# Causal attention: masked exponentials cleared on GpSimd, and transfers and norm work cut into pieces

**Profile.** One profiled execution on the slowest core, in us unless ns is written; L12 is line 12 of the kernel. 1 busy time (PEld: TensorE's weight loads), 2 busy tenths in 40 slices (PEclk: granted clock), 3 DMA queues, 4 the chain that ended last, 5 costly groups with the idle time before them and its releaser, 6 DMA issues. The chain is left out here.

```text
span 7191.3 us, 112814 instructions
## 1 busy us (share of the span) xinstructions
PE 6393.3 (89%) x32836; PEld 2893.1 (40%) x32836; DVE 5636.5 (78%) x8275; ACT 4051.2 (56%) x6177; POOL 3124.1 (43%) x2234
## 2 busy tenths in 40 slices
PE   7888888888888888887898989889898998999999
PEld 3334444444444444444333334333333333333333
DVE  3338999999999999996878777777777784666766
ACT  4446666666666666663365656555555666545454
POOL 2118888888888888886212020211111100111111
PEclk9988999999999999998799999999999999999999
DMA  7515555556555555554110110101010100000000
GB/s 112 82 38 202 204 200 192 204 195 205 196 200 195 200 192 203 196 200 124 27 24 10 23 20 18 21 12 25 9 25 8 24 4 17 18 18 18 18 20 14
DMA packets 383790, 667.35 MB, mean 93 GB/s; under 512 B 251890, under 2 KB 261818, under 8 KB 383002
## 3 DMA queue, kind: packets, MB, share of 16 engines
q1 hardware_dynamic: 375442, 642.85, 28.7%
q0 software_dynamic: 3840, 12.85, 1.1%
q10 hardware_dynamic: 3912, 4.59, 0.3%
HBM read 591.41 MB, written 38.85 MB: 88 GB/s over the span
## 5 line engine op out<-in xcount | busy, mean ns | idle before, releaser
L1666 ACT ACTIVATE at_E<-at_ST 128x512 f32<-128x512 f32 (+3 forms) x2944 | 1414.8, 550 | 1086.6 <-PE at_ST L1500 691.4
L1793 DVE TENSOR_REDUCE at_pm<-at_MX 128x1 f32<-128x512 f32 (+3 forms) x2912 | 1683.5, 623 | 368.1 <-PE at_MX L1476 244.6
L1027 POOL TENSOR_TENSOR mb_hc<-mb_hs,mb_cs 128x785 f32<-128x785 f32 x1024 | 1745.6, 1715 | 377.7 <-DVE mb_hs L962 346.0
L726 PE MATMUL mb_PY<-mb_hc,mb_ident 128*128 128x512 f32 (+1 forms) x4096 | 1526.0, 509 | 0.0
L962 DVE TENSOR_TENSOR_SCAN mb_hs<-mb_dA,mb_carry,mb_PB 128x785 f32<-128x785 f32 x576 | 1065.7, 1850 | 90.6 <-DVE mb_PB L946 30.5
L1476 PE MATMUL at_MX<-at_KS,at_QS 96*128 96x512 bf16 (+3 forms) x2912 | 1063.8, 372 | 71.8 <-DVE at_pm L1793 53.8
L1500 PE MATMUL at_ST<-at_QS,at_KS 98*128 98x512 bf16 (+3 forms) x3488 | 945.4, 331 | 85.1 <-DMA at_QS<-at_m 71.2
L726 PEld LDWEIGHTS mb_PY<-mb_hc,mb_ident 128*128 128x128 f32 x4096 | 759.3, 197 | 627.8 <-issue 521.1
L946 DVE TENSOR_TENSOR mb_PB<-mb_du,mb_PB 128x785 f32<-128x785 f32 x768 | 738.4, 961 | 81.4 <-PE mb_PB L713 69.7
L1519 PE MATMUL at_PO<-at_E,at_V 128*32 128x512 f32 (+3 forms) x6976 | 716.4, 498 | 14.3 <-ACT at_O L1673 14.1
L2009 POOL TENSOR_TENSOR at_Y<-at_O,at_rec 128x512 f32<-128x512 f32 (+1 forms) x56 | 64.6, 1153 | 1484.4 <-DVE at_rec L1807 1484.4
(11 more groups left out here) (296 smaller groups left out, 8284.2 us busy)
## 6 DMA issues: line engine op xcount, KB each, us to landing
mb_cs<-scratch_bc_rows SPq DMA_DIRECT2D x512, 785.0 KB, 4.2
mb_bs<-scratch_bc_rows SPq DMA_DIRECT2D x256, 392.5 KB, 4.0
tok_img<-in_x_dram SPq DMA_DIRECT2D x16, 784.0 KB, 14.1
at_QS<-at_parts SPq DMA_DIRECT2D x192, 52.0 KB, 2.2
at_QS<-at_parts SPq DMA_DIRECT2D x192, 48.0 KB, 2.1
mo_x<-scratch_x SPq DMA_DIRECT2D x50, 128.0 KB, 2.4
mo_h<-scratch_h SPq DMA_DIRECT2D x50, 128.0 KB, 2.5
mb_G<-scratch_g_rows SPq DMA_DIRECT2D x32, 197.2 KB, 5.4
```

Source lines behind the costliest of these rows:

```text
L726: mm = pe.matmul(PY[:, lo:hi], ident[:], hc[n % KB][:, lo:hi], start=False, stop=n == S - 1, skip_group_check=True)
L1027: pool.tensor_tensor(hc[n % KB][:], hs[n % KB][:], cs[:, n % KB, :], ALU.mult).then_inc(hc_r, 1)
L1666: act.activation(E[(SOFF[j] + e) % 4][:, hh, a:z], ST[ring(par, 2 * (SOFF[j] + e) + hh, 2 * NSI)][:, a:z], ACT.Exp, scale=SC).then_inc(e_r, 1)
L1793: dve.tensor_reduce(pm[:, i % 4, h, c:c + 1], MX[ring(par, TOFF[j] + n, NTI)][:, 0:w], AX.X, ALU.max).then_inc(mx_r, 1)
```

**Old kernel.**

| what | value |
|---|---|
| median of 3 runs | 7196.84 us (7195.9 to 7203.32) |
| profiled execution | 7193.1 us, span 7191.3 us |
| PE busy | 6393.3 us (89%) |
| DVE busy | 5636.5 us (78%) |
| ACT busy | 4051.2 us (56%) |
| POOL busy | 3124.1 us (43%) |
| 3900 to 4325 us, in the attention | PE 374.78, DVE 325.77, ACT 241.68, POOL 72.16 us of 425 |

**Computes.**

```python
h = _rmsnorm(x, ln1_w)
q = (h @ wq.T)...; k = (h @ wk.T)...; v = (h @ wv.T)...
q = q * cos + _rotate_half(q) * sin
k = k * cos + _rotate_half(k) * sin
scores = jnp.einsum('bhtd,bhsd->bhts', q, k) / jnp.sqrt(jnp.float32(HD))
causal = jnp.tril(jnp.ones((Tx, Tx), dtype=bool))
scores = jnp.where(causal[None, None], scores, jnp.float32(-1e+30))
att = jax.nn.softmax(scores, axis=-1)
y = jnp.einsum('bhts,bhsd->bhtd', att, v)...
x = x + y @ wo.T
```

**Change tried.** The matmuls with `mask_k` go, and `mask_k` with them. In the diagonal steps GpSimd instead clears the masked 128 columns of both heads in `E` after the exponentials, with one `affine_select` behind a one-column multiply, and the product with `V` waits on a semaphore of its own. The 72 stack transfers of the next image, before in two bursts of 36, are issued in twelve pieces of six, and later. The norm is made in three pieces at other steps, and the steps of the transposes, projections and values move. `LEAD`, the number of maxima tiles made ahead of an image, goes from 96 to 104.

```diff
-    LEAD = 96
+    LEAD = 104
-    LN0, TR0, V0 = 2, 32, 91
+    MOMENT_AT, SQUARE_AT, NORM_AT = (8, 19), 13, (9, 24, 33)
+    TR0, V0 = 42, 99
-    QK0 = [44, 48, 59, 63, 67, 76, 80]
+    QK0 = [59, 63, 67, 75, 79, 91, 95]
+    STACK0 = (QK0[3] + 8, QK0[6] + 8)
...
-                                if s == QK0[3] + 8:
-                                    stack(b + 1, 1 - par, 0)
-                                if s == QK0[6] + 8:
-                                    stack(b + 1, 1 - par, 1)
+                                for half in range(2):
+                                    for a in range(6):
+                                        if s == STACK0[half] + (3, 2)[half] * a:
+                                            stack(b + 1, 1 - par, half, a)
...
                         mm = pe.matmul(dst, KS[par][:, kv, k * P:k * P + P], QS[par][:, h, a:a + w],
-                                       start=True, stop=not diag)
-                        if diag:
-                            mm = pe.matmul(dst_bank[:, dd:dd + P], identb[:], mask_k[:], start=False, stop=True)
+                                       start=True, stop=True)
...
-                    pe.wait_ge(e_r, b * (2 * NSI) + 2 * (SOFF[j] + e + 2) + 4)
+                    crossed = crossings(j, e + 1)
+                    if crossed > crossings(j, e - 1):
+                        pe.wait_ge(masked, b * 2 * NB + crossed + 1)
+                    else:
+                        pe.wait_ge(e_r, b * (2 * NSI) + 2 * (SOFF[j] + e + 2) + 4)
...
-                    pool.wait_ge(n_dve, gb * 2 + n + 1 + 2)
+                    if n < 2:
+                        pool.wait_ge(n_dve, gb * 2 + n + 1 + 2)
...
+                    if n == 2:
                         pool.wait_ge(n_pool, c + 8)
                         pool.tensor_tensor(stt[:, 6, :], stt[:, 7, :], half_neg[:], ALU.pow).then_inc(n_pool, 1)
...
+                def clear_future(b, j, e):
+
+                    g = b * NSI + (SOFF[j] + e)
+                    a = crossing(j, e)
+                    rows = E[(SOFF[j] + e) % 4][:, :, a:a + P]
+                    pool.wait_ge(masked, b * 2 * NB + crossings(j, e))
+                    pool.wait_ge(e_r, 2 * g + 2 + 4)
+                    pool.tensor_tensor(pad[:], half_neg[:, 0:1], half_neg[:, 0:1], ALU.mult)
+                    pool.affine_select(rows, rows, [[0, 2], [1, P]], ALU.is_ge, zero, base=0, channel_multiplier=-1).then_inc(masked, 1)
...
+                            if crossing(j, e) is not None:
+                                clear_future(b, j, e)
```

**After the run.** Run time went down by 2.2%.

The changed kernel takes 7040.62 us (7024.85 to 7045.97, four runs) beside 7200.08 us for the kernel before (7195.9 to 7204.64): a ratio of 0.9775, 95% interval 0.9757 to 0.9793, so 159.5 us less. The predicted time was 7048 us. The profiled execution took 7044.02 us, its span is 7042.3 us.

A forecast was written before the change was run, and what follows sets the result against it. TensorE was taken to pace the attention stage, VectorE close behind. Gains of 71 + 59 + 48 = 178 us, less 30 us taken off, led from 7200.08 us before to a forecast of 7048 us, range 7005 to 7110 us.

The forecast's parts named there:

- Cutting up the burst of 36 transfers: SyncE's queue in attention: burst moved to step 83, in pieces of six, ends TensorE's wait for the maxima, 71 us.
- Cutting up the norm of the next image on GpSimd: GpSimd in attention: norm pieces at steps 9, 24, 33 clear the division's way, seven times 8.4, about 59 us.
- Removing 800 mask matmuls at 0.06 us each: TensorE in attention: priced by pitch to the next matmul, not by 172.8 us busy, 800 cost 48 us.
- The cost of a select: GpSimd, diagonal steps: 400 selects of 256 elements, each with a small multiply; a select about 0.7 us, which fits.
- The other way that was named: GpSimd paces 400 diagonal steps if select with multiply takes 2.5 us: adds 400 us, about 7420 us; slower given 0.06.
- 30 us taken off for VectorE and for products delayed by the clearing: Attention: VectorE takes back some of the 178 us gain and clearing delays a few products; 30 us off.

The follow-up runs named there:

- the schedule alone: The changed kernel with the mask matmuls put back and the selects taken out, keeping new step numbers and transfers and norm in pieces: 7040.37 us, ratio 0.978.

**Why the total was right and two of its terms were not.**

The forecast was 7048 us, 7005 to 7110, and 7040.62 us came. The main cause of the gain is the schedule, not the select: the new step numbers with the mask matmuls kept took 7040.37 us, the same as the whole change, against 7199.17 us for the kernel before. What went are two waits of TensorE, each behind a long run of work in the queue of another engine, and with the second wait some time at the slow clock. Cutting up the first run of work was worth 64 us, cutting up the second on top of that 91 us, together 155 of the 159 us.

- **Cutting up the burst of 36 transfers that stack the next image's queries and keys, put at 71 us: right.** With this alone the kernel took 7135.25 us, 64 us less. TensorE's wait for the row maxima went from 71.2 us to none in its list of waits. The maxima were two transfers of 4 KB behind 36 stack transfers that SyncE issued at 0.65 us each. No slow clock was saved here: TensorE's idle time fell by 75 us, and the time lost to the clock was 63 us where it had been 55. Why not is open, as the granted clock was 0.50 behind this wait too.
- **Cutting up the norm of the next image on GpSimd, put at 59 us: the mechanism right, the size too small.** With this norm put back into one chain in the new schedule the kernel took 7131.52 us, 91 us more than without. TensorE's wait for the division of the attention's output, which stood behind the chain, went back from 14.6 to 70.1 us, 56 us, as forecast. The term left out the clock: after 8.34 us of waiting TensorE ran at a granted clock of 0.50, its 1.2 GHz level, and a 512-column matmul took 0.43 us to the next instead of 0.22. Over the attention, the chain in one piece shows 53 us more idle time of TensorE and about 35 us more lost to the clock, together 88 of the 91 us.
- **Removing 800 mask matmuls at 0.06 us each, put at 48 us: wrong.** The step that failed was to take the pitch of a matmul, the distance to the next one's start, as time on the path. The full change and the same schedule with mask matmuls differ by 0.25 us in their medians. In the old schedule, the kernel without mask matmuls and without anything in their place took 7186.2 us, 13 us less than before. TensorE did lose work, some 35 us of it at full clock between the schedule alone and the full change, but its idle time grew by 21 us and the time lost to the clock by about 9, the latter within the uncertainty of these sums. The pitch itself was well read: the Trainium skill's page "TensorE: Matmul & The Clock Gate", section "Wait — 56ns, not 53.3ns?", has 55.6 ns for 128 columns at full clock, and the trace's 0.06 us agrees.
- **What took the freed time.** Between the schedule alone and the full change TensorE's listed waits grow by 19.5 of these 21 us: 6.4 us is the new wait for the selects, 8.8 us are waits for results of VectorE (its row maxima from 57.1 to 60.1 us, the rest smaller ones), 2.4 us for ScalarE's exponentials and 2.0 us for the maxima's transfer. With the masking simply left out of the old schedule, the wait for VectorE's row maxima grew by 11.0 us and the one for the maxima's transfer by 5.7 us. VectorE was busy 1945 of 2413 us. That its row maxima hold the pace is likely from this, but no run shortened them.
- **The cost of a select, put at 0.7 us: near enough.** It takes 0.41 us and its multiply 0.19 us, and while the two keep GpSimd busy for 238 us in the attention, TensorE waits for the selects only 6.4 us. The other way that was named, GpSimd pacing the diagonal steps at 2.5 us for a select, did not come.
- **30 us taken off for VectorE and for products delayed by the clearing: right in the sum, for another reason.** The two waits together gave back more than their length, 159 us; what was taken back was the mask term.

So the total is right in part by luck: 48 us for the mask matmuls were too much, the 30 us taken off and the 32 us missing from the norm's term made up for it, and the transfers' term was 7 us too high.

The step not foreseen is how much the parts hang together. The select with the old schedule took 7224.02 us, 25 us longer than before and 38 us longer than with the masking simply left out. There selects stood behind the norm chain and the division behind a select: TensorE's new wait for the selects was 19.9 us, its whole idle time 9 us longer than with the masking left out, and the time lost to the clock 93 us instead of 69. Without any select, making the norm in pieces is worth 91 us; the select needs those pieces, and adds nothing.

**What to carry to other kernels.**

Read the longest waits before the busiest instructions: two waits of TensorE of about 8 and 10 us, each seven times in the attention of eight images, were worth nearly all of 159 us, and 800 matmuls with 172.8 busy us were worth 0.25 us in the new schedule and 13 us in the old. Where an engine waits that long, look at what stands ahead in the releasing queue, and cut the long run into pieces rather than speeding it up. Look for a slow stretch behind a long TensorE wait, but test whether it goes with the wait: here about 35 us went with the division's wait and none with the transfers'. Price an instruction taken off a busy engine only where the trace shows that no other engine holds the pace there.

**What the runs showed of the hardware.**

- A DMA of 4 KB and one of about 52 KB held SyncE's queue for nearly the same time, 0.61 to 0.65 us each, so 36 transfers made a queue of 23 us.
- On GpSimd a power of 25 elements per partition took 4.33 us, longer than a product of 1600 elements (2.87 us) and ten times a select of 256 elements (0.41 us).
- With the transfers' wait of 71.2 us gone and the division's kept, TensorE lost 63 us to the slow clock, beside 55 us with both; with both gone it lost 23 us. A long wait taken away did not always give back the slow stretch behind it.
- Taking matmuls away did not raise TensorE's granted clock in either schedule: the stage's mean went from 0.96 to 0.95 when the mask matmuls were left out, and from 0.99 to 0.98 between the schedule alone and the full change. The 0.01 each is the last digit of these means.
